# Grid values of a decoder's cross attention: one addition and one store for both halves of a tile

## The chip, the cores and the metric

The kernel runs on one core of a Trainium2 chip. The metric is device time in microseconds, the median of several executions. Five engines work beside each other, each on its own list of instructions: TensorE (PE in the profile; its weight loads are PEld), VectorE (DVE), ScalarE (ACT), GpSimd (POOL) and SyncE (SP, which here only starts transfers). They wait for each other by semaphores. A letter q behind an engine's name (DVEq) stands for its sequencer, which runs register arithmetic, waits and jumps.

## What is computed

One layer of a decoder on 32 batches of 256 tokens of 256 features: linear attention, cross attention with 16 heads, and a mixture of eight experts, each with a residual and a layer norm. The part around the change is the cross attention. Its keys and values come from two sources: 256 rows of a side input, and 77 rows of a "grid" per batch (ctx in the reference):

```python
k = keys @ Wk.T + bk
gk = key_grid @ Wgk.T + bgk
k_new = jnp.concatenate([k, gk], axis=1)
v = values @ Wv.T + bv
gv = key_grid @ Wgv.T + bgv
v_new = jnp.concatenate([v, gv], axis=1)
att = jnp.einsum('bhqd,bhdk->bhqk', q, k_new) * scale
att = jax.nn.softmax(att, axis=-1)
out = jnp.einsum('bhqk,bhkd->bhqd', att, v_new)
```

## The kernel before

The program has four blocks, one behind the other: `prepare`, `attention_and_router`, `experts`, `combine`.

`prepare` computes gk and gv of all 32 batches and writes them to DRAM, and meanwhile loads every weight and splits it into a high and a low half (a product is then three matmuls). The 2464 grid rows are worked in six groups of up to 462 (`GROUPS`). In a group there are eight key tiles (128 features by 462 rows) and, in steps of 128 rows, up to four value tiles (128 rows by 1024 features). A value tile is computed in two halves of 512 features, one bank of PSUM each, so there are 44 halves. TensorE takes key tiles and value halves in turn (`keys`, `values`, from L257 on). VectorE adds the bias to each half, from PSUM into one of four buffers `gv_out` (L354), after two waits: that the products are there (`gv_full`) and that the buffer's last store has landed (`gv_stored`, from the fifth half on). SyncE stores each half (L244). After every fourth half VectorE also makes the low half of one piece of a weight (L339), and SyncE loads the next piece.

`attention_and_router` runs one period per batch. Its list is the same for all engines (`periods`, L527): some periods are written out, the middle ones are one loop, the last ones are written out again. On TensorE, ScalarE, GpSimd and SyncE the loop covers batches 1 to 30; on VectorE batch 1 is written out as well and the loop covers batches 2 to 30 (`first=2`, L1198), so VectorE passes through its loop 29 times and jumps back 28 times. A period goes through eight head pairs j; in each, TensorE makes four score tiles (L705), VectorE masks them (L1002, in the order of the heads m = 0 to 3), ScalarE exponentiates (L892), GpSimd and VectorE weigh them (L1238, L1013), TensorE transposes (L728) and multiplies by the values (L741).

```python
def periods(eng, period, first=1):
    for p in range(-1, first):
        period(p)
    with eng.Fori(first, B - 1) as p:
        period(p)
    period(B - 1)
    period(B)
```

Each engine's instructions stand in one list in the order of the program: what `prepare` gives it comes in front of what its loop gives it.

Of the kernel before, what the change touches and what calls it, by code (L numbers as in the profile page):

```python
# [15 lines left out]
ALU = mybir.AluOpType  # L16
ACT = mybir.ActivationFunctionType
AX = mybir.AxisListType
F32 = mybir.dt.float32
# [6 lines left out]
P = 128  # L26
# [6 lines left out]
XF = XH * DK  # L33
PAIRS = XH // 2
# [15 lines left out]

RING = 2
OUTS = 4
GROUP = 6 * G
GROUPS = [(c, min(GROUP, B * G - c)) for c in range(0, B * G, GROUP)]
CHAIN = 10
# [31 lines left out]
def wait(eng, sem, value):  # L87

    if not isinstance(value, int) or value > 0:
        eng.wait_ge(sem, value)  # L90
# [20 lines left out]
def decoder_kernel(nc, io):  # L111
    with ExitStack() as keep:
        def dram(name, shape):
            return nc.dram_tensor(name, shape, F32, kind="Internal").ap()

        x2_dram = dram("x2_dram", [B, P, TT, C])
        slots_dram = dram("slots_dram", [E * CAP, C])
        rows_dram = dram("rows_dram", [E * CAP, C])


        consts = keep.enter_context(nc.sbuf_tensor("consts", [P, 3 * P + NL + E], F32))
        weight = keep.enter_context(nc.sbuf_tensor("weight", [P, TILES], F32))
        gather_at = keep.enter_context(nc.sbuf_tensor("gather_at", [P, TILES], I32))
        half_pow = keep.enter_context(nc.sbuf_tensor("half_pow", [P, TT], F32))
        gk_dram = dram("gk_dram", [PAIRS, P, B * G])
        gv_dram = dram("gv_dram", [B * G, XF])
        with ExitStack() as w:
            def sb(name, shape, dt=F32):
                return w.enter_context(nc.sbuf_tensor(name, shape, dt))

            def split(name, shape):
                return sb(name + "_hi", shape, F32R), sb(name + "_lo", shape, F32R)

            def sems(name):
                return [w.enter_context(nc.semaphore(f"{name}{i}")) for i in range(OUTS)]

            weights = Weights(
                wqkv=split("wqkv", [P, KC, 3 * C]), wproj=sb("wproj", [P, KC, C]), wq=split("wq", [P, KC, XF]),
                wk=split("wk", [P, KC, XF]), wv=split("wv", [P, KC, XF]), wo=split("wo", [P, PAIRS, C]),
                wgate=sb("wgate", [P, KC, E]), col_bias=sb("col_bias", [P, 3, PAIRS]),  # L140
                row_bias=sb("row_bias", [P, 4, C]), gk_out=sb("gk_out", [P, OUTS, GROUP]),
                gv_out=sb("gv_out", [P, OUTS, 512]), gk_stored=sems("gk_stored"), gv_stored=sems("gv_stored"))
            prepare(nc, io, consts, weights, gk_dram, gv_dram)
            attention_and_router(nc, io, consts, weights, weight, gather_at, half_pow, x2_dram, slots_dram, gk_dram,
                                 gv_dram)
        experts(nc, io, consts, slots_dram, rows_dram)
        combine(nc, io, weight, gather_at, half_pow, x2_dram, rows_dram)


def prepare(nc, io, consts, weights, gk_dram, gv_dram):  # L150
# [6 lines left out]
    with ExitStack() as ctx:  # L157
# [17 lines left out]
        gk_bias = sb("gk_bias", [P, PAIRS])  # L175
        bv_rows = sb("bv_rows", [P, PAIRS, P])
        gk_ps = [ctx.enter_context(nc.psum_tensor(f"gk_ps{i}", [P, 512], F32)) for i in range(OUTS)]
        gv_ps = [ctx.enter_context(nc.psum_tensor(f"gv_ps{i}", [P, 512], F32)) for i in range(OUTS)]
        staged = [sem(f"staged{i}") for i in range(STAGES)]
        stage_rounded, stage_split = sem("stage_rounded"), sem("stage_split")  # L180
        ctx_loaded = [sem(f"ctx_loaded{i}") for i in range(2)]
# [16 lines left out]

        def value_tiles():

            return [(g, t, rows, c0 + t, i) for g, (c0, size) in enumerate(GROUPS) for t, rows in token_tiles(size)
                    for i in range(2)]

        def piece_after(n):

            return first + n // 4 if n % 4 == 3 and first + n // 4 < len(stages) else None

        @block.sync
        def _(sp):
            def load_piece(n):  # L210
                wait(sp, stage_split, n - STAGES + 1)
                src = stages[n][0]
                sp.dma_start(stage[:, n % STAGES, 0:src.shape[-1]], src).then_inc(staged[n % STAGES], 16)

            def load_group(g):
                c0, size = GROUPS[g]
                wait(sp, ctx_split, g - 1)
                batches = slice(c0 // G, (c0 + size) // G)
                for k in range(KC):
                    sp.dma_start(ctx_in[:, g % 2, k, 0:size].rearrange("p (b n) -> p b n", n=G),  # L220
                                 io["f_t"][batches, :, k, S:NK].rearrange("b p n -> p b n")
                                 ).then_inc(ctx_loaded[g % 2], 16)

            load_group(0)
            load_piece(0)
            load_piece(1)
            for dst, name in ((weights.col_bias, "col_bias"), (v_bias, "v_bias")):
                sp.dma_start(dst[:, :, :], io[name]).then_inc(biases_loaded, 16)
            load_piece(2)
            load_piece(3)  # L230
            load_group(1)
            sp.dma_start(consts[:, :], io["consts"]).then_inc(weights_loaded, 16)
            for n in range(first, first + STAGES):
                load_piece(n)
            for dst, name in whole:
                sp.dma_start(dst[:, :, :], io[name]).then_inc(weights_loaded, 16)
            group = 0
            for n, (g, t, rows, token, i) in enumerate(value_tiles()):
                if g > group:
                    group = g  # L240
                    if g + 1 < len(GROUPS):
                        load_group(g + 1)
                sp.wait_ge(gv_ready, n + 1)
                sp.dma_start(gv_dram[token:token + rows, i * 512:i * 512 + 512],  # L244
                             weights.gv_out[0:rows, n % OUTS, :]).then_inc(weights.gv_stored[n % OUTS], 16)
                piece = piece_after(n)
                if piece is not None and piece + STAGES < len(stages):
                    load_piece(piece + STAGES)

        @block.tensor  # L250
        def _(pe):
# [7 lines left out]
            def part(w, cols):  # L259
                return [h[:, :, cols] for h in w]  # L260
# [4 lines left out]
                products(gk_ps[n % OUTS][:, 0:size], part(wgk, slice(j * P, j * P + P)), part(ctx_t[g % 2], slice(0, size))  # L265
                         ).then_inc(gk_full, 1)

            def values(n, g, t, rows, i):
                wait(pe, gv_ready, n - OUTS + 1)
                products(gv_ps[n % OUTS][0:rows, :], part(ctx_t[g % 2], slice(t, t + rows)),  # L270
                         part(wgv, slice(i * 512, i * 512 + 512))).then_inc(gv_full, 1)

            tiles = value_tiles()
            done = 0
            for g in range(len(GROUPS)):
                pe.wait_ge(ctx_split, g + 1)
                if g == 0:
                    pe.wait_ge(stage_split, KC)
                for j in range(PAIRS):
                    keys(PAIRS * g + j, g, j)  # L280
                    if g == 0 and j == 0:
                        pe.wait_ge(stage_split, first)
                    if done < len(tiles) and tiles[done][0] == g:
                        _, t, rows, _, i = tiles[done]
                        values(done, g, t, rows, i)
                        done += 1
            pe.wait_ge(stage_split, len(stages))
            pe.wait_ge(weights_loaded, 16 * (len(whole) + 1))
# [15 lines left out]
        def _(act):  # L304
# [15 lines left out]
            for n in range(n_gk):  # L320
# [5 lines left out]
                               bias=gk_bias[:, j:j + 1]).then_inc(gk_ready, 1)  # L326
                if n > 0:
                    store(n - 1)
                piece = piece_after(n)
                if piece is not None:  # L330
                    round_piece(piece)
            store(n_gk - 1)
# [2 lines left out]
        def _(dve):  # L335
# [12 lines left out]
            split_piece(2)  # L348
            split_piece(3)
            dve.wait_ge(biases_ready, 2)  # L350
            for n, (g, t, rows, token, i) in enumerate(value_tiles()):
                dve.wait_ge(gv_full, n + 1)
                wait(dve, weights.gv_stored[n % OUTS], 16 * (n // OUTS))
                dve.tensor_tensor(weights.gv_out[0:rows, n % OUTS, :], gv_ps[n % OUTS][0:rows, :],  # L354
                                  gv_bias[0:rows, i * 512:i * 512 + 512], ALU.add).then_inc(gv_ready, 1)
                piece = piece_after(n)
                if piece is not None:
                    split_piece(piece)
            for i in range(2):
# [9 lines left out]
        def _(pool):  # L369
            for g, (c0, size) in enumerate(GROUPS):  # L370
                pool.wait_ge(ctx_loaded[g % 2], 16 * KC * (g // 2 + 1))
                if g >= 2:
                    pool.wait_ge(gk_full, PAIRS * (g - 1))
                    pool.wait_ge(gv_full, PAIRS * (g - 1))
                stand(pool, p_stood)
                src = ctx_in[:, g % 2, :, 0:size]
                hi, lo = (h[:, :, 0:size] for h in ctx_t[g % 2])
# [5 lines left out]
def attention_and_router(nc, io, consts, weights, weight, gather_at, half_pow, x2_dram, slots_dram, gk_dram, gv_dram):  # L383

    with ExitStack() as ctx:
# [150 lines left out]
        def _(sp):  # L536
# [79 lines left out]
            n_gk, n_gv = grid_tiles()  # L616
            for i in range(OUTS):
                sp.wait_ge(weights.gk_stored[i], 16 * len(range(i, n_gk, OUTS)))
                sp.wait_ge(weights.gv_stored[i], 16 * len(range(i, n_gv, OUTS)))
            load_x(0)  # L620
            sp.wait_ge(pool_zeros, 1)
            slot_rows = slots_dram.rearrange("(n p t) c -> n p (t c)", p=P, t=TT)
# [704 lines left out]
def token_tiles(size):  # L1327

    return [(t, min(P, size - t)) for t in range(0, size, P)]


def grid_tiles():

    return len(GROUPS) * PAIRS, sum(2 * len(token_tiles(size)) for _, size in GROUPS)


def half(i):
# [444 lines left out]
```

## Time and profile before

| | us |
|---|---|
| median of 3 executions | 2815.47 (2813.52 to 2815.55) |
| the profiled execution, its own time | 2815.32 |
| its span, from the first to the last instruction | 2813.1 |
| `prepare` | 0 to 146 |
| first periods, written out | 146 to 313.6 |
| TensorE's loop from the end of its first pass to its last jump | 313.6 to 2395.9 |
| last periods, experts, combine | 2395.9 to 2813.1 |

All times in rows of the trace count from the start of the span. "[idle before <- releaser]" at a row's end says how long the engine had been idle and which event came last; "issue" means that the profile shows nothing that it waited for.

### The profile page before, as it was taken

To read this page: it belongs to the slowest core of one execution; us is meant where nothing else is said; L and a number is where in the kernel's file an instruction comes from. 1 tells how busy PE (TensorE), PEld (TensorE's weight loads), DVE (VectorE), ACT (ScalarE), POOL (GpSimd) and SP (SyncE) were. 2 spreads that over 40 slices of the span, in tenths; PEclk is the share of its full clock that TensorE was granted. 3 is DMA by queue.
4 is the path that set the end of the run, shared out by engine and by line. 5 is a ranking of instruction groups with operands and counts; after the bars stand their busy time and mean duration, and the time that the engine had idled before them with its cause. 6 is when DMAs were issued, how large, how long until landed. Compare 5 with 4: busy or idle time off the path is not lost. (4 is left out here: it accounts for less than half of the span.)

```text
span 2813.1 us, 65728 instructions
## 1 busy us (share of the span) xinstructions
PE 2561.1 (91%) x17680; PEld 2013.3 (72%) x17680; DVE 1731.2 (62%) x6432; ACT 1696.9 (60%) x4624; POOL 1419.2 (50%) x1429
## 2 busy tenths in 40 slices
PE   7979999999999999999999999999999999959920
PEld 6867777777777777777777777777777777649920
DVE  3446666666666666666666666666666666535556
ACT  3336666666666666666666666666666666636623
POOL 1135555555555555555555555555555555510057
PEclk9989999999999999999999999999999999979965
DMA  8531111111111111111111111111111111033146
GB/s 260 195 106 44 43 43 40 43 43 42 42 41 42 38 43 42 42 40 38 41 40 40 41 40 40 39 39 40 39 40 37 33 36 38 19 153 136 67 148 218
DMA packets 135835, 179.52 MB, mean 64 GB/s; under 512 B 56452, under 2 KB 79375, under 8 KB 133469
## 3 DMA queue, kind: packets, MB, share of 16 engines
q1 hardware_dynamic: 122588, 155.30, 18.3%
q0 software_dynamic: 6144, 12.37, 1.5%
q10 hardware_dynamic: 6912, 10.10, 1.0%
q14 instruction: 167, 1.36, 0.2%
q8 instruction: 24, 0.39, 0.1%
HBM read 128.38 MB, written 53.74 MB: 65 GB/s over the span
## 5 line engine op out<-in xcount | busy, mean ns | idle before, releaser
L1238 POOL TENSOR_SCALAR prob<-prob,inv_total 128x333 f32<-128x333 f32 x512 | 586.2, 1145 | 846.6 <-DVE inv_total L1008 846.5
L1002 DVE CUSTOM_DVE_ANT_0 masked<-score,mask_add 128x333 f32<-128x333 f32 x1024 | 479.4, 502 | 622.7 <-PE score L705 467.5
L892 ACT ACTIVATE prob<-masked,low 128x333 f32<-128x333 f32 x1024 | 576.9, 566 | 327.0 <-DVE low L1002 326.6
L899 ACT ACTIVATE prob_t<-prt 128x384 f32<-128x384 f32 x1024 | 475.9, 494 | 287.7 <-PE prt L728 286.0
L728 PE MATMUL prt<-consts,prob 128*128 128x128 f32 x3072 | 467.7, 275 | 20.3 <-POOL prob L1238 19.9
L741 PE MATMUL score<-prob_t,v_s 128*64 128x256 f32 (+1 forms) x3072 | 388.6, 388 | 34.1 <-DVE low L1002 33.4
L728 PEld LDWEIGHTS prt<-consts,prob 128*128 128x128 f32 x3072 | 353.8, 141 | 51.7 <-POOL prob L1238 30.4
L705 PE MATMUL score<-k_s,q_s 64*128 64x333 f32 x2048 | 360.3, 468 | 0.0
L741 PEld LDWEIGHTS score<-prob_t,v_s 128*64 128x64 f32 (+1 forms) x3072 | 198.8, 136 | 144.2 <-issue 39.6
L1212 POOL TENSOR_SCALAR mask_add<-mask_in 128x1024 bf16<-128x1024 uint8 x256 | 272.6, 1065 | 21.6
L1013 DVE TENSOR_SCALAR prob<-prob,inv_total 128x333 f32<-128x333 f32 x512 | 258.6, 505 | 18.2
L705 PEld LDWEIGHTS score<-k_s,q_s 64*128 64x128 f32 x2048 | 178.2, 186 | 89.4 <-issue 42.8
L1008 DVE RECIPROCAL inv_total<-total 128x1 f32<-128x1 f32 x1024 | 161.8, 158 | 84.2 <-ACT prob L892 84.0
L892 ACT ACTIVATION_READ_ACCUMULATOR prob<-masked,low 128x1 f32 x1024 | 192.6, 188 | 0.0
L1632 POOL DMA_INDIRECT got<-rows_dram,at x64 | 66.9, 1045 | 226.0 <-DVE at L1669 213.0
L639 PEld LDWEIGHTS proj<-x_t_hi,wq_hi 128*128 128x128 f32 x512 | 95.8, 187 | 118.1 <-issue 117.1
L639 PE MATMUL o_proj<-wo_hi,o_t_hi 128*128 128x256 f32 x512 | 167.1, 326 | 10.9 <-DVE o_t_lo L1018 10.8
L639 PE MATMUL proj<-x_t_hi,wq_hi 128*128 128x256 f32 x512 | 171.0, 334 | 0.7 <-DVE x_t_lo L1069 0.7
L639 PE MATMUL proj<-f_t_hi,wk_hi 128*128 128x256 f32 x512 | 165.9, 324 | 0.0
L639 PE MATMUL proj<-f_t_hi,wk_lo 128*128 128x256 f32 x512 | 144.2, 282 | 0.0
L639 PE MATMUL o_proj<-wo_hi,o_t_lo 128*128 128x256 f32 x512 | 144.0, 281 | 0.0
L639 PE MATMUL proj<-f_t_lo,wk_hi 128*128 128x256 f32 x512 | 144.0, 281 | 0.0
(197 smaller groups left out, 5756.7 us busy)
## 6 DMA issues: line engine op xcount, KB each, us to landing
mask_in<-in_mask SPq DMA_DIRECT2D x128, 256.0 KB, 2.7
v_s<-gv_dram SPq DMA_DIRECT2D x64, 154.0 KB
k_s<-gk_dram SPq DMA_DIRECT2D x256, 38.5 KB, 1.8
gk_dram<-gk_out ACTq DMA_DIRECT2D x40, 231.0 KB, 3.1
gv_dram<-gv_out SPq DMA_DIRECT2D x32, 256.0 KB, 3.7
x_t_in<-in_x_t SPq DMA_DIRECT2D x32, 256.0 KB, 2.7
f_t_in<-in_f_t SPq DMA_DIRECT2D x32, 256.0 KB, 3.9
x_in<-in_x SPq DMA_DIRECT2D x32, 256.0 KB, 3.8
```

Source lines behind the costliest of these rows:

```text
L639: mm = pe.matmul(out, x[:, k], y[:, k], start=first and at == 0, stop=last and at == n - 1, **how)
L705: pe.matmul(score[m][:, 0:NK], q_s[half(i), j % RING, t * P:t * P + P], k_s[half(i), j % RING, :], start=True, stop=True).then_inc(score_f ...
L728: mm = pe.transpose(prt[m % 2][:, k * P:k * P + P], prob[:, m, k * P:k * P + P], ident)
L741: mm = pe.matmul(score[0][half(i), 0:S], v_s[0:rows, k, h * DK:h * DK + DK], prob_t[0:rows, i, k, :], start=(k == 0), stop=(k == 2))
L892: act.activation(prob[:, m, 0:NK], masked[:, m, :], ACT.Exp, bias=low[:, c:c + 1], scale=-1.0, accum_out=total[:, c:c + 1]).then_inc(prob_ ...
L899: act.activation(prob_t[:, i, :, t * P:t * P + P], prt[m % 2][:, 0:PW].rearrange("p (k q) -> p k q", k=3), ACT.Copy).then_inc(prob_t_ready, 1)
L1002: dve.tensor_tensor_reduce(masked[:, m, :], score[m][:, 0:NK], mask_add[:, c % (4 * RING), :], -SCALE, 3e38, ALU.add, ALU.min, low[:, c:c ...
L1008: dve.reciprocal(inv_total[:, c:c + 1], total[:, c:c + 1]).then_inc(inv_ready, 1)
L1013: dve.tensor_scalar(prob[:, m, 0:NK], prob[:, m, 0:NK], inv_total[:, c:c + 1], None, ALU.mult).then_inc(dve_weighted, 1)
L1212: pool.tensor_scalar(mask_add[:, slot:slot + 4, 0:S], mask_in[:, u % 2, half_at:half_at + 4, :], MASKED, 1.0, ALU.mult, ALU.mult).then_inc ...
L1238: pool.tensor_scalar(prob[:, m, 0:NK], prob[:, m, 0:NK], inv_total[:, c:c + 1], None, ALU.mult).then_inc(pool_weighted, 1)
L1632: pool.indirect_dma_start(out=got[:, i, t, :], out_offset=None, in_=rows_dram, in_offset=bass.IndirectOffsetOnAxis(ap=at[:, i, t:t + 1], a ...
```

## The change

Both halves of a value tile go into one PSUM tile over two banks (`gv_ps`, now 1024 wide, two of them). TensorE makes two key tiles, then both halves of a value tile. VectorE adds the bias to all 1024 features in one instruction, and SyncE stores them in one transfer of 512 KB. `gv_out` has two buffers of 1024 in place of four of 512. VectorE waits no longer for `gv_stored`; TensorE does, before it starts the products of the tile after next, which VectorE's next use of the buffer waits for. So 44 additions become 22, and the 40 waits of VectorE for a store go: 62 instructions fewer in front of VectorE's loop. TensorE's list gets 20 waits longer in front of its loop, SyncE's has 22 stores fewer. GpSimd waits for half as many `gv_full`.

```diff
+VOUTS = 2
...
-                gv_out=sb("gv_out", [P, OUTS, 512]), gk_stored=sems("gk_stored"), gv_stored=sems("gv_stored"))
+                gv_out=sb("gv_out", [P, VOUTS, XF]), gk_stored=sems("gk_stored", OUTS), gv_stored=sems("gv_stored", VOUTS))
...
-        gv_ps = [ctx.enter_context(nc.psum_tensor(f"gv_ps{i}", [P, 512], F32)) for i in range(OUTS)]
+        gv_ps = [ctx.enter_context(nc.psum_tensor(f"gv_ps{i}", [P, XF], F32)) for i in range(VOUTS)]
...
-        def piece_after(n):
+        def piece_after(n, every):
 
-            return first + n // 4 if n % 4 == 3 and first + n // 4 < len(stages) else None
+            return first + n // every if n % every == every - 1 and first + n // every < len(stages) else None
...
-                sp.dma_start(gv_dram[token:token + rows, i * 512:i * 512 + 512],
-                             weights.gv_out[0:rows, n % OUTS, :]).then_inc(weights.gv_stored[n % OUTS], 16)
-                piece = piece_after(n)
+                sp.dma_start(gv_dram[token:token + rows, :], weights.gv_out[0:rows, n % VOUTS, :]
+                             ).then_inc(weights.gv_stored[n % VOUTS], 16)
+                piece = piece_after(n, 2)
...
-            def values(n, g, t, rows, i):
-                wait(pe, gv_ready, n - OUTS + 1)
-                products(gv_ps[n % OUTS][0:rows, :], part(ctx_t[g % 2], slice(t, t + rows)),
-                         part(wgv, slice(i * 512, i * 512 + 512))).then_inc(gv_full, 1)
+            def values(n, g, t, rows):
+                wait(pe, gv_ready, n - VOUTS + 1)
+                wait(pe, weights.gv_stored[n % VOUTS], 16 * (n // VOUTS))
+                for i in range(2):
+                    cols = slice(i * 512, i * 512 + 512)
+                    mm = products(gv_ps[n % VOUTS][0:rows, cols], part(ctx_t[g % 2], slice(t, t + rows)), part(wgv, cols))
+                mm.then_inc(gv_full, 1)
...
-                    if done < len(tiles) and tiles[done][0] == g:
-                        _, t, rows, _, i = tiles[done]
-                        values(done, g, t, rows, i)
+                    if j % 2 == 1 and done < len(tiles) and tiles[done][0] == g:
+                        _, t, rows, _ = tiles[done]
+                        values(done, g, t, rows)
...
                 dve.wait_ge(gv_full, n + 1)
-                wait(dve, weights.gv_stored[n % OUTS], 16 * (n // OUTS))
-                dve.tensor_tensor(weights.gv_out[0:rows, n % OUTS, :], gv_ps[n % OUTS][0:rows, :],
-                                  gv_bias[0:rows, i * 512:i * 512 + 512], ALU.add).then_inc(gv_ready, 1)
-                piece = piece_after(n)
+                dve.tensor_tensor(weights.gv_out[0:rows, n % VOUTS, :], gv_ps[n % VOUTS][0:rows, :], gv_bias[0:rows, :],
+                                  ALU.add).then_inc(gv_ready, 1)
+                piece = piece_after(n, 2)
...
-                    pool.wait_ge(gv_full, PAIRS * (g - 1))
+                    pool.wait_ge(gv_full, PAIRS // 2 * (g - 1))
```

VectorE's list in `prepare`, from the last piece of the weight wgv on, before (a bracket names the semaphores that an instruction, or a wait in front of it, waits for):

```order
L339 TENSOR_TENSOR wgv_lo<-stage,wgv_hi 128x1024 [waits stage_rounded] x2
L354 TENSOR_TENSOR gv_out<-gv_ps0,gv_bias 128x512 [waits gv_full,biases_ready]
L354 TENSOR_TENSOR gv_out<-gv_ps1,gv_bias 128x512 [waits gv_full]
L354 TENSOR_TENSOR gv_out<-gv_ps2,gv_bias 128x512 [waits gv_full]
L354 TENSOR_TENSOR gv_out<-gv_ps3,gv_bias 128x512 [waits gv_full]
L339 TENSOR_TENSOR wqkv_lo<-stage,wqkv_hi 128x768 [waits stage_rounded]
L354 TENSOR_TENSOR gv_out<-gv_ps0,gv_bias 128x512 [waits gv_stored0,gv_full]
```

and the same place after the change:

```order
L342 TENSOR_TENSOR wgv_lo<-stage,wgv_hi 128x1024 [waits stage_rounded] x2
L356 TENSOR_TENSOR gv_out<-gv_ps0,gv_bias 128x1024 [waits gv_full,biases_ready]
L356 TENSOR_TENSOR gv_out<-gv_ps1,gv_bias 128x1024 [waits gv_full]
L342 TENSOR_TENSOR wqkv_lo<-stage,wqkv_hi 128x768 [waits stage_rounded]
L356 TENSOR_TENSOR gv_out<-gv_ps0,gv_bias 128x1024 [waits gv_full]
```

Four additions between two pieces of a weight have become two of twice the width, and the wait for `gv_stored` is gone from VectorE.

TensorE's list at the fifth key tile of the first group, before:

```order
L255 MATMUL gk_ps0<-ctx_t0_hi,wgk_lo 128x462
L255 MATMUL gv_ps0<-wgv_hi,ctx_t0_hi 128x512 [waits gv_ready]
L255 MATMUL gv_ps0<-wgv_lo,ctx_t0_hi 128x512
L255 MATMUL gv_ps0<-wgv_hi,ctx_t0_lo 128x512
L255 MATMUL gv_ps0<-wgv_hi,ctx_t0_hi 128x512
L255 MATMUL gv_ps0<-wgv_lo,ctx_t0_hi 128x512
L255 MATMUL gv_ps0<-wgv_hi,ctx_t0_lo 128x512
L255 MATMUL gk_ps1<-ctx_t0_hi,wgk_hi 128x462 [waits gk_ready]
```

and at the sixth after it:

```order
L255 MATMUL gk_ps1<-ctx_t0_hi,wgk_lo 128x462
L255 MATMUL gv_ps0<-wgv_hi,ctx_t0_hi 128x512 [waits gv_stored0,gv_ready]
L255 MATMUL gv_ps0<-wgv_lo,ctx_t0_hi 128x512
L255 MATMUL gv_ps0<-wgv_hi,ctx_t0_lo 128x512
L255 MATMUL gv_ps0<-wgv_hi,ctx_t0_hi 128x512
L255 MATMUL gv_ps0<-wgv_lo,ctx_t0_hi 128x512
L255 MATMUL gv_ps0<-wgv_hi,ctx_t0_lo 128x512
L255 MATMUL gv_ps0<-wgv_hi,ctx_t0_hi 128x512
```

Twelve matmuls of a value tile now stand behind twelve of two key tiles, and the first of them waits for a store.

## Rows read from the trace of the kernel before

**Rows 1.** The page: busy time of each engine, share of the span, instructions.

```profile
PE 2561.1 (91%) x17680; PEld 2013.3 (72%) x17680; DVE 1731.2 (62%) x6432; ACT 1696.9 (60%) x4624; POOL 1419.2 (50%) x1429
```

**Rows 2.** Stretches: length, busy time (instructions) of PE, PEld, DVE, ACT, POOL; clock, DMA.

```profile
0.00:146.00 146.00, 129.12 (x592) 105.98 (x592) 53.63 (x64) 43.46 (x63) 17.15 (x17) 1.00 0.67 219
313.60:2395.90 2082.30, 2024.88 (x14387) 1567.24 (x14386) 1360.90 (x5337) 1356.84 (x3887) 1187.15 (x1189) 1.00 0.14 40
```

**Rows 3.** Jumps at the end of a pass, by engine: durations, first and last start.

```profile
L530 PEldq COMPARE_BRANCH  x30: 83/215/234, 313.6 to 2395.9; - x30
L530 DVEq COMPARE_BRANCH  x29: 55/63/72, 383.9 to 2396.4; - x29
```

**Rows 4.** Stretches as in Rows 2: TensorE's second pass, and one of the later passes.

```profile
313.60:383.36 69.76, 69.54 (x499) 54.07 (x498) 46.81 (x185) 46.72 (x135) 41.12 (x41) 1.00 0.16 44
1030.60:1102.60 72.00, 69.83 (x499) 54.04 (x498) 46.91 (x185) 46.79 (x135) 40.94 (x41) 1.00 0.15 42
```

**Rows 5.** Waits of TensorE from 1030.6 to 1102.6: total, times, longest.

```profile
PE score L741 <- DVE low L1002: 1.3, 1, 1.3
PE prt L728 <- POOL prob L1238: 0.7, 1, 0.7
```

**Rows 6.** Waits of VectorE over the whole span.

```profile
DVE masked L1002 <- issue: 103.7, 58, 3.7
```

**Rows 7.** VectorE in order of time around a jump: start, duration, instruction, idle before.

```profile
1246.42 0.16 DVE L1136 SCALAR_TENSOR_TENSOR weight<-rank,p_top 128x2 f32 x1
1250.03 0.51 DVE L1002 CUSTOM_DVE_ANT_0 masked<-score,mask_add 128x333 f32<-128x333 f32 x1 [3.44 <-issue]
...
1252.52 0.50 DVE L1002 CUSTOM_DVE_ANT_0 masked<-score,mask_add 128x333 f32<-128x333 f32 x1 [1.55 <-ACT prob L892]
```

**Rows 8.** The same instructions where VectorE enters its loop for the first time.

```profile
315.73 0.51 DVE L1002 CUSTOM_DVE_ANT_0 masked<-score,mask_add 128x333 f32<-128x333 f32 x1 [1.88 <-PE score L705]
...
316.87 0.50 DVE L1002 CUSTOM_DVE_ANT_0 masked<-score,mask_add 128x333 f32<-128x333 f32 x1 [0.20 <-issue]
```

**Rows 9.** VectorE later in the pass of Rows 7.

```profile
1280.11 1.09 DVE L990 TENSOR_SCALAR tok<-x,r_mv,r_rstd 128x256 f32<-128x256 f32 x2 [0.38 <-issue]
...
1312.42 0.51 DVE L1002 CUSTOM_DVE_ANT_0 masked<-score,mask_add 128x333 f32<-128x333 f32 x1 [0.17 <-issue]
```

**Rows 10.** The loop's line from 1244 to 1252: jump, and first instruction of the next pass.

```profile
L530 DVEq COMPARE_BRANCH  x1: 63/63/63, 1246.7 to 1246.7; - x1
...
L530 ACTq COMPARE_BRANCH  x1: 45/45/45, 1247.5 to 1247.5; - x1
...
L530 ACTq FUSED_REGOPS  x1: 50/50/50, 1247.7 to 1247.7; - x1
L530 DVEq FUSED_REGOPS  x1: 63/63/63, 1249.6 to 1249.6; - x1
```

**Rows 11.** Instruction queue, packets, MB, share: in the loop (313.6 to 2395.9).

```profile
q14 instruction: 143, 1.17, 0.2%
```

**Rows 12.** The same queue in one pass (1102.6 to 1174.3), and the page's whole-span row of q8.

```profile
q14 instruction: 5, 0.04, 0.2%
...
q8 instruction: 24, 0.39, 0.1%
```

**Rows 13.** The same queue from 1246.5 to 1249.0, in the pass of Rows 7.

```profile
q14 instruction: 1, 0.01, 0.9%
```

**Rows 14.** `prepare`, groups of VectorE: count, busy us, mean ns, idle before; then its store waits.

```profile
L354 DVE TENSOR_TENSOR gv_out<-gv_ps,gv_bias 128x512 f32<-128x512 f32 x32 | 22.1, 690 | 48.1 <-PE gv_ps L255 48.1
...
L345 DVE TENSOR_TENSOR gv_bias<-v_bias 128x1024 f32<-128x1024 f32 x1 | 1.2, 1227 | 0.3 <-DMA v_bias<-in_v_bias 0.3
...
L90 DVEq EVENT_SEMAPHORE  x40: 21/21/21, 28.8 to 130.6; - x40
```

**Rows 15.** One addition of `prepare` in order of time; and the landing of the 44 stores.

```profile
47.35 0.69 DVE L354 TENSOR_TENSOR gv_out<-gv_ps,gv_bias 128x512 f32<-128x512 f32 x1 [1.96 <-PE gv_ps L255]
...
DMA to landing us min/median/max: 2.0/3.7/6.7
```

More of the change, by code:

```diff
@@ L132, in split, with sems @@
                 return sb(name + "_hi", shape, F32R), sb(name + "_lo", shape, F32R)
-            def sems(name):
-                return [w.enter_context(nc.semaphore(f"{name}{i}")) for i in range(OUTS)]
+            def sems(name, n):
+                return [w.enter_context(nc.semaphore(f"{name}{i}")) for i in range(n)]
             weights = Weights(
@@ L199, in value_tiles @@
         def value_tiles():
-            return [(g, t, rows, c0 + t, i) for g, (c0, size) in enumerate(GROUPS) for t, rows in token_tiles(size)
-                    for i in range(2)]
-        def piece_after(n):
-            return first + n // 4 if n % 4 == 3 and first + n // 4 < len(stages) else None
+            return [(g, t, rows, c0 + t) for g, (c0, size) in enumerate(GROUPS) for t, rows in token_tiles(size)]
+        def piece_after(n, every):
+            return first + n // every if n % every == every - 1 and first + n // every < len(stages) else None
         @block.sync
@@ L237, in _ @@
             group = 0
-            for n, (g, t, rows, token, i) in enumerate(value_tiles()):
+            for n, (g, t, rows, token) in enumerate(value_tiles()):
                 if g > group:
@@ L328, in _ @@
                     store(n - 1)
-                piece = piece_after(n)
+                piece = piece_after(n, 4)
                 if piece is not None:
@@ L350, in _ @@
             dve.wait_ge(biases_ready, 2)
-            for n, (g, t, rows, token, i) in enumerate(value_tiles()):
+            for n, (g, t, rows, token) in enumerate(value_tiles()):
                 dve.wait_ge(gv_full, n + 1)
-                wait(dve, weights.gv_stored[n % OUTS], 16 * (n // OUTS))
-                dve.tensor_tensor(weights.gv_out[0:rows, n % OUTS, :], gv_ps[n % OUTS][0:rows, :],
-                                  gv_bias[0:rows, i * 512:i * 512 + 512], ALU.add).then_inc(gv_ready, 1)
-                piece = piece_after(n)
+                dve.tensor_tensor(weights.gv_out[0:rows, n % VOUTS, :], gv_ps[n % VOUTS][0:rows, :], gv_bias[0:rows, :],
+                                  ALU.add).then_inc(gv_ready, 1)
+                piece = piece_after(n, 2)
                 if piece is not None:
@@ L618, in _ @@
                 sp.wait_ge(weights.gk_stored[i], 16 * len(range(i, n_gk, OUTS)))
-                sp.wait_ge(weights.gv_stored[i], 16 * len(range(i, n_gv, OUTS)))
+            for i in range(VOUTS):
+                sp.wait_ge(weights.gv_stored[i], 16 * len(range(i, n_gv, VOUTS)))
             load_x(0)
@@ L1332, in grid_tiles @@
 def grid_tiles():
-    return len(GROUPS) * PAIRS, sum(2 * len(token_tiles(size)) for _, size in GROUPS)
+    return len(GROUPS) * PAIRS, sum(len(token_tiles(size)) for _, size in GROUPS)
 def half(i):
```

## The prediction

> **What bounds the kernel now.** Read the busy times first [rows 1]: TensorE is busy 91% of the span, no other engine over 62%. Then ask where TensorE is not busy. In `prepare` it works 129.12 of 146.00 us, and in the loop 2024.88 of 2082.30 us at a granted clock of 1.00, which is 2.4 GHz [rows 2]. So 57 us of the loop are idle on the engine that sets the pace, about 2 us in each pass.
>
> The next view shows that these 2 us are not in every pass. TensorE's second pass, from 313.60 to 383.36, took 69.76 us with 69.54 busy; a later one took 72.00 with 69.83 busy [rows 4]. The work is the same (x499 matmuls, x185 instructions of VectorE), only the idle time differs. TensorE's jumps stand at 313.6 and 2395.9 [rows 3], so the 28 passes after the second take (2395.9 - 383.36) / 28 = 71.88 us on average, 2.12 more than the second.
>
> What happens in those 2.12 us? In the slow pass TensorE waits 1.3 us for VectorE's masked scores and 0.7 us for GpSimd's weighed ones [rows 5]; these are the first results of VectorE in a new pass, or what follows from them. VectorE in turn is late for no reason that the profile can name: before the first masking of a pass it sits idle for 3.44 us with "issue" behind it [rows 7]. Over the span there are 103.7 us of this in 58 places [rows 6], and 28 of the 58 are such places. VectorE jumps at 1246.7 and its next instruction, a register operation, starts at 1249.6, 2.9 us later; ScalarE, on the same loop, jumps at 1247.5 and goes on at 1247.7 [rows 10]. When VectorE came into its loop for the first time, without a jump, there was no such stop: it waited 1.88 us for scores, as it should [rows 8]. That first entry belongs to the 69.76 us pass.
>
> The transfers explain it. The instruction queue q14 moves 143 packets while the loop runs, 1.17 MB, so 8 KB each [rows 11]; five in one pass [rows 12], three in the first pass, and 28 x 5 + 3 = 143. One of them comes between 1246.5 and 1249.0, during the stop [rows 13]. They are VectorE's program being fetched again. Counting every record of VectorE, waits and register operations included, a pass has 309 instructions. The stops within the pass lie at the 12th (the 1.55 us before the third masking, put down to ScalarE, which was long done [rows 7]), at the 140th and at the 268th [rows 9]: 128 instructions apart. So the program comes in pieces of 8 KB with 128 instructions, of 64 bytes each, and the loop lies on four of them: 11 + 128 + 128 + 42 instructions. The fifth packet is the piece behind the loop, asked for ahead. When the jump comes, the first piece is gone; it is fetched (stop one), and after 11 instructions the second is missing too (stop two).
>
> ScalarE's pass has 270 records, more than two pieces, so it lies on three at least. None of the five packets is left for it, and its jump costs 0.2 us [rows 10]. So such a memory holds at least three pieces and, with the one asked for ahead, presumably four.
>
> **The change part by part.** *VectorE's place in its program.* 22 additions and all 40 waits [rows 14] leave the list in front of the loop. The loop moves 62 instructions towards the front, over fixed piece borders: 11 + 62 = 73 instructions now lie on its first piece, then 128, then 108. That is three pieces and one ahead, where it was four and one ahead. This is ScalarE's case, so nothing is fetched again and both stops go. Every pass should then be like the second one: 28 x 2.12 = **59.3 us less**. Bounds from the rows nearest: at the least the two waits of TensorE go, 28 x 2.0 = 56 us [rows 5]; at the most every pass shrinks to its busy time, 28 x (71.88 - 69.54) = 65.5 us [rows 4]. A jump that hits still costs some 0.2 us on VectorE, which the second pass did not have. I cost it at nothing, because VectorE had 1.88 us to spare there [rows 8]; without that cover it is 28 x 0.2 = 5.6 us. What is late next: nothing within reach, TensorE is then busy in 69.54 of 69.76 us, and VectorE in only 46.81 [rows 4].
>
> *One wide addition.* Two additions of 690 ns become one of between 1.23 us (the addition of 1024 elements outside PSUM) and 1.38 us (twice 690) [rows 14]. VectorE is not the bound in `prepare`: it waits 1.96 us for TensorE before each half [rows 15]. Cost: 0.
>
> *Order on TensorE.* The matmuls are the same, and key tiles two in a row have four banks as before. Cost: 0.
>
> *The wait for the store, now on TensorE.* Behind it is everything that TensorE does in `prepare`. An addition and the next are 0.69 + 1.96 = 2.65 us apart [rows 15], which is TensorE's time for a key tile and a half. A whole tile with its two key tiles is 5.3 us. Tile n + 2 starts two such steps minus its own products after tile n ends: 2 x 5.3 - 2.65 = 7.95 us. Of these the addition takes up to 1.38, which leaves 6.6 us for the store. Stores of half the size land 2.0 to 6.7 us after issue, 3.7 in the median [rows 15]. A store of 512 KB has the bytes of two halves, the second of which today is issued about 0.6 us earlier; so it should land within 6.7 + 0.6 = 7.3 us. At worst TensorE loses 0.7 us at the first tile of each of five groups, when context and weights are being loaded: 3.5 us. At best 0, and I take 0, since the median is far from 6.6. SyncE's stores stand in the same places between its loads, half as many, so no load comes later than by the longer addition. GpSimd's wait for `gv_full` counts the same products.
>
> **Sum.** The profiled execution took 2815.32, as good as the median of 2815.47. 2815.3 - 59.3 = **2756 us**. Own range: 2815.3 - 65.5 = 2750, to 2815.3 - 56 + 5.6 + 3.5 = 2768; I put the low end at 2749.
>
> **Rivals.**
>
> *One stop stays (2777 us).* The memory could hold fewer pieces on VectorE than I infer from ScalarE. Then the head of the loop is still gone at each jump, but the first piece now has 73 instructions, time enough to fetch the second, and only stop two goes. Today the third masking starts 2.49 us after the first [rows 7]; at the first entry 1.14 us [rows 8]. That is 28 x 1.35 = 38 us less. Against it: ScalarE's jump of 0.2 us. The Trainium skill has a rule of this kind: the page "Runtime: NRT & Kernel Launch", section "Instruction fetch mechanics", says that most engines hold 32 KiB of program in just two blocks of 16 KiB, and that a taken branch out of these stalls. By that rule the loop would miss its head at every jump before and after, and the sum would stay near 2815. The trace agrees with the stall but not with the block: packets here are of 8 KB [rows 11].
>
> *The loop's place does not matter (2815 us).* The front part gets shorter, but the loop's borders stay where they are, say because the list is laid out anew behind `prepare`. Then only `prepare` changes, by 0 to 3.5 us. Against it: counted from VectorE's first record, its packets come at every 128th instruction through `prepare`, the written-out periods and into the loop.
>
> *TensorE's loop falls out of its memory (2836 us, slower).* TensorE's list is 20 waits longer in front of its loop. Its program comes in 24 packets of 16 KB in queue q8, 0.39 MB [rows 12], none of them while its loop runs. At 64 bytes these are 256 instructions; a pass has 1121 records and lies on five or six pieces. If the 20 push it from five to six, and its memory does not hold that, TensorE itself stops at each jump, with nothing to cover it. Priced by VectorE's stop of 2.9 us less its normal jump [rows 10]: 28 x 2.85 = 80, so 2756 + 80. It decides if the pass now ends less than 20 instructions behind a border, 20 in 256 or 8%, and no spare piece is held, which no row shows; I give half.
>
> **How the numbers follow.** Forecast 0.81, one stop stays 0.07, the place does not matter 0.06, TensorE's loop 0.04, others 0.02. A measurement of this kernel can tell about 0.2% (5.6 us) from no change. Faster: 0.81 + 0.07, less than 0.01 of the rest, 0.88. Same: 0.07, with half of the others. Slower: 0.05, likewise. The forecast's own range leaves out just under 2 in 10, so it is the range: 2749 to 2768.
>
> **What would show it.** Right: q14 drops from 143 packets in the loop to a handful; the 28 idles of about 3.5 us before the first masking are gone, so "issue" before masking falls to a few us; VectorE's jump takes 0.2 us; TensorE's waits for masked and weighed scores vanish and its jumps are 69.8 us apart; 22 additions of 1.2 to 1.4 us. Wrong: five packets a pass again, packets in q8 during the loop, or an idle of TensorE before value products put down to the stores of `gv_dram`.

## The result, and the profile after

| | before | after |
|---|---|---|
| median of 4 executions each | 2814.49 us (2813.01 to 2815.55) | 2747.52 us (2744.66 to 2751.15) |
| ratio, 95% interval | | 0.9763 (0.9746 to 0.978) |
| the profiled execution, its own time | 2815.32 us | 2747.69 us |
| its span | 2813.1 us | 2745.9 us |

The change is faster by 67.0 us. The forecast was 2756, with 2749 to 2768 as its range: the sign and the mechanism came out as said, the time lies 1.5 us below the range. The place and the size of every difference follow below.

First the busy times on the page of the kernel after, which answer to [rows 1]:

```profile
PE 2553.2 (93%) x17680; PEld 2018.1 (73%) x17680; DVE 1703.4 (62%) x6410; ACT 1692.0 (62%) x4624; POOL 1430.1 (52%) x1429
```

VectorE has 22 counted instructions less (the 40 waits were never counted as busy), and TensorE's share rose because the span shrank. Next come the stretches of the kernel after, in the columns of [rows 2]: `prepare`, TensorE's loop, its second pass, the pass after that, and a stretch as long as a pass in the part of the loop where the slow pass of [rows 4] lay (it begins 8.7 us behind a jump).

```profile
0.00:146.00 146.00, 128.60 (x592) 105.54 (x592) 46.30 (x42) 43.40 (x63) 20.43 (x17) 1.00 0.65 219
315.41:2328.50 2013.09, 2012.97 (x14387) 1569.52 (x14385) 1340.89 (x5337) 1351.73 (x3887) 1195.34 (x1189) 1.00 0.14 41
315.41:385.05 69.64, 69.52 (x499) 54.12 (x498) 46.30 (x185) 46.50 (x135) 41.38 (x41) 1.00 0.14 42
385.05:454.50 69.45, 69.45 (x499) 54.16 (x498) 46.23 (x185) 46.65 (x135) 41.21 (x41) 1.00 0.14 44
1018.41:1087.80 69.39, 69.39 (x498) 54.10 (x497) 46.24 (x184) 46.60 (x135) 41.20 (x42) 1.00 0.14 42
```

The loop has the same 14387 matmuls as in [rows 2], but takes 2013.09 us in place of 2082.30, and TensorE is idle for 0.12 us of it in place of 57.4. A later pass no longer takes more time than the second one; it is even a little shorter. The jumps on the loop's line, now L532, give the mean: (2328.5 - 385.05) / 28 = 69.41 us a pass, against 71.88 [rows 3].

The transfers of the instruction queue in that loop answer to [rows 11], and the whole-span row of q8 to [rows 12]:

```profile
q14 instruction: 2, 0.02, 0.0%
```

```profile
q8 instruction: 24, 0.39, 0.1%
```

143 packets of 8 KB have become 2. VectorE's own waits over the whole span answer to [rows 6]. This is the one row of masking that is left:

```profile
DVE masked L1005 <- PE score L708: 564.7, 256, 6.2
```

"issue" is gone: the first masking of every head pair, 256 of them, now waits for scores, where 228 did before. Around one jump, the loop's line on VectorE, as in [rows 10], and then VectorE in order of time, as in [rows 7]:

```profile
L532 DVEq COMPARE_BRANCH  x2: 56/56/56, 1218.4 to 1287.8; - x2
L532 DVEq FUSED_REGOPS  x2: 62/62/63, 1218.6 to 1288.1; - x2
```

```profile
385.18 0.16 DVE L1139 SCALAR_TENSOR_TENSOR weight<-rank,p_top 128x2 f32 x1
387.19 0.51 DVE L1005 CUSTOM_DVE_ANT_0 masked<-score,mask_add 128x333 f32<-128x333 f32 x1 [1.85 <-PE score L708]
...
388.77 0.50 DVE L1005 CUSTOM_DVE_ANT_0 masked<-score,mask_add 128x333 f32<-128x333 f32 x1
```

The jump's successor starts 0.2 to 0.3 us after it, not 2.9. The idle before the first masking is 1.85 us and has a cause, the scores: this is the 1.88 us of the first entry [rows 8]. The third masking starts without a stop.

TensorE's waits over the span, the rows that answer to [rows 5]; the wait for scores behind VectorE's `low` is left once, where over the span before it came 29 times and took 33.4 us:

```profile
PE o_proj L642 <- DVE o_t_lo L1021: 4.3, 3, 1.9
PE prt L731 <- POOL prob L1241: 1.8, 5, 0.5
PE score L744 <- DVE low L1005: 0.3, 1, 0.3
```

In `prepare`, the wide addition and its store, answering to [rows 14, 15]:

```profile
L356 DVE TENSOR_TENSOR gv_out<-gv_ps,gv_bias 128x1024 f32<-128x1024 f32 x16 | 19.6, 1224 | 54.8 <-PE gv_ps L255 54.8
```

```profile
DMA to landing us min/median/max: 2.9/3.2/6.5
```

The addition takes 1.224 us, the low end of what was estimated (1.23 to 1.38). The 22 larger stores land after 3.2 us in the median and 6.5 at worst, inside the 6.6 that were there. TensorE has no wait for them in any row.

Where the 67.3 us of the two spans lie, by the jumps of the two traces and the start of the first score matmul:

| stretch | before, us | after, us | difference |
|---|---|---|---|
| start to the first score matmul of the periods | 180.05 | 181.87 | +1.8 |
| the second pass | 69.77 | 69.64 | -0.1 |
| the 28 later passes | 28 x 71.875 | 28 x 69.41 | -69.0 |

These rows leave less than 0.1 us for all the rest. The +1.8 us at the front is not VectorE's `prepare`, whose last instruction started at 144.87 us in place of 145.23. It lies in the short stretch behind, 160 to 182 us, in which TensorE is idle for 8 of 22 us: of the kernel before, then of the one after,

```profile
160.00:182.00 22.00, 13.95 (x67) 10.63 (x68) 7.24 (x22) 4.01 (x8) 4.62 (x5) 0.77 0.32 101
```

```profile
160.00:182.00 22.00, 14.09 (x51) 10.89 (x50) 6.18 (x17) 3.27 (x7) 4.62 (x5) 0.69 0.30 91
```

The granted clock is 0.77 before and 0.69 after: TensorE was at 1.2 GHz for 10.2 us of it before and for 13.6 after, and as busy did 51 matmuls in place of 67. That the change does this is not shown: the first score matmul comes at 183.25 us in `after_again`, the same kernel, and at 182.26 and 180.20 us in `after_v20` and `after_v20_again`, one kernel too, so traces of one kernel differ here by 1.4 to 2.1 us.

### The profile page after: what moved, and what is told of

Its sections match the earlier page's. It is cut to its first block and busy times, and to the rows that moved or that the text cites. A ratio compares the mean times of both kernels' runs of the same rounds, so it can differ in the third digit from the quotient of the medians.

```text
span 2745.9 us, 65663 instructions
## 1 busy us (share of the span) xinstructions
PE 2553.2 (93%) x17680; PEld 2018.1 (73%) x17680; DVE 1703.4 (62%) x6410; ACT 1692.0 (62%) x4624; POOL 1430.1 (52%) x1429
## 5 line engine op out<-in xcount | busy, mean ns | idle before, releaser
L1241 POOL TENSOR_SCALAR prob<-prob,inv_total 128x333 f32<-128x333 f32 x512 | 593.6, 1159 | 773.0 <-DVE inv_total L1011 773.0
L1016 DVE TENSOR_SCALAR prob<-prob,inv_total 128x333 f32<-128x333 f32 x512 | 237.5, 464 | 18.1
L888 ACT ACTIVATE v_s<-score 128x512 f32<-128x512 f32 x128 | 76.5, 597 | 127.8 <-PE score L642 127.8
```

Source lines behind the costliest of these rows:

```text
L888: act.activation(v_s[:, t, cols], score[k][:, :], ACT.Copy).then_inc(v_ready, 1)
L1016: dve.tensor_scalar(prob[:, m, 0:NK], prob[:, m, 0:NK], inv_total[:, c:c + 1], None, ALU.mult).then_inc(dve_weighted, 1)
L1241: pool.tensor_scalar(prob[:, m, 0:NK], prob[:, m, 0:NK], inv_total[:, c:c + 1], None, ALU.mult).then_inc(pool_weighted, 1)
```

## The experiments

All but the repeats shift a loop against its pieces and change nothing else. The edit is a semaphore `pad` that nobody waits for, and n instructions that add to it, spread over the tiles of `prepare` in the list of one engine. The first one is shown in full, the others by their line.

### The loop's place alone

`after_v62` gives the changed kernel back its 62 instructions on VectorE; `before_v66` moves the loop of the kernel before by 66 (11 + 128 - 66 = 73 on the first piece, as after the change) and leaves its narrow additions, its waits and its 44 stores.

```diff
+        pad = sem("pad")
         block = ctx.enter_context(nc.Block())
...
                 piece = piece_after(n, 2)
                 if piece is not None:
                     split_piece(piece)
+                for _ in range(62 * (n + 1) // 22 - 62 * n // 22):
+                    dve.sem_inc(pad, 1)
```

```diff
+                for _ in range(66 * (n + 1) // 44 - 66 * n // 44):
+                    dve.sem_inc(pad, 1)
```

> The changed kernel with 62 empty instructions (each adds 1 to a semaphore that nobody waits for) spread over VectorE's part of the preparation, so that its loop lies where it lay before. Theory (the loop's place over the pieces of its program): five packets a pass in the instruction queue again, VectorE stops 3.5 us before the first masking of each pass, passes of 71.9 us, 2814 to 2818 us in all. Rival (the wide addition and store are the gain): stays at 2747 us.

> The kernel before, with 66 empty instructions spread over VectorE's part of the preparation: its loop moves 66 places back, which over pieces of 128 is the place that it has in the changed kernel. Theory: two or three packets in the whole loop, passes of 69.4 us, 2745 to 2750 us. Rival (what is gained comes from the 22 additions, stores and 40 waits that went): stays at 2814 us, or a few us above it for 66 more instructions.

Measured: `after_v62` 2819.61 us (2815.64 to 2822.21, 10 runs) against 2818.34 of the kernel before on that chip, ratio 1.0005 (0.9995 to 1.0015); 71.93 us a pass. `before_v66` 2748.17 us (2745.84 to 2751.08, 4 runs), ratio 0.9753 (0.9737 to 0.977); 69.43 a pass. The waits of VectorE over the span and the instruction queue in the loop, of `after_v62`:

```profile
DVE masked L1008 <- issue: 105.1, 58, 4.0
```

```profile
q14 instruction: 143, 1.17, 0.2%
```

and of `before_v66`, whose queue shows 2 packets and whose only row of masking is

```profile
DVE masked L1005 <- PE score L708: 562.5, 256, 4.8
```

`after_v62` lies 1.6 us above its expected range, as the kernel before does by 0.3 us on that chip. So the two halves of the change part cleanly. All of the gain is the loop's place: 66 empty instructions bring it to the kernel before, and 62 take it from the changed one, with the 58 stops of [rows 6] back in full. The wide addition, the wide store and the wait on TensorE are worth nothing that can be measured: `before_v66` and the change, with the same place, differ by 0.65 us in the median, and their ratios, 0.9753 and 0.9763, lie in each other's interval; `after_v62` and the kernel before, with the other place, are the same to within 0.15%.

### How many pieces are held: three places on the border

```diff
+                for _ in range(20 * (n + 1) // 22 - 20 * n // 22):
+                    dve.sem_inc(pad, 1)
```

`after_v20` has this line, `after_v40` and `after_v22` the same with 40 and 22. By the count the loop's 309 instructions then lie as 53 + 128 + 128, 33 + 128 + 128 + 20 and 51 + 128 + 128 + 2.

> The changed kernel with 20 empty instructions on VectorE in front of its loop: 53 + 128 + 128 instructions, the loop just fits on three pieces. Theory: nothing is fetched in the loop after its first pass, 2744 to 2751 us. Rival (the gain falls off with each place that the loop moves back): a third of the gain is lost, some 2769 us.

> The changed kernel with 40 empty instructions on VectorE in front of its loop: 33 + 128 + 128 + 20, four pieces again, but with 33 instructions on the first. Theory: five packets a pass, one stop at the jump (some 3.5 us before the first masking) and none at the second piece, which is fetched while the 33 run: 1.35 us a pass better than two stops, 2777 to 2785 us. Rival (any four pieces cost the same): 2815 us. Rival (a longer first piece hides it): 2747 us.

> The changed kernel with 22 empty instructions on VectorE in front of its loop, two more than after_v20: by the count the loop lies as 51 + 128 + 128 + 2, its last two instructions on a fourth piece. Theory (held are three pieces and the one asked for ahead, exactly): entering the fourth piece asks for a fifth, which takes the place of the loop's first; so 143 packets of q14 in the loop, VectorE's jump some 3 us, one stop a pass as in after_v40 and no second one, since 51 instructions are longer than those 33: 70.3 to 70.6 us a pass, 2774 to 2784 us. Rival (what decides is how much of the loop lies on the fourth piece, or the count is off by a few instructions): two instructions too many change nothing, 2 packets, 69.3 us a pass, 2743 to 2750 us.

| | place | us, median (range, runs) | ratio, 95% | q14 in the loop | later pass, us |
|---|---|---|---|---|---|
| `after_v20` | 53+128+128 | 2745.11 (2743.71 to 2745.28, 4) | 0.9741 (0.9724 to 0.9757) | 2 | 69.30 |
| `after_v40` | 33+128+128+20 | 2778.44 (2776.16 to 2779.49, 4) | 0.9858 (0.9841 to 0.9874) | 143 | 70.48 |
| `after_v22` | 51+128+128+2 | 2823.17 (2813.38 to 2829.49, 10) | 1.0032 (1.002 to 1.0043) | 142 | 72.13 |

`after_v20` and `after_v40` came as the theory said. In `after_v20` the second and the later passes are equal, and TensorE is busy for all of them; its second pass and a later one:

```profile
315.76:385.05 69.29, 69.29 (x499) 54.13 (x498) 46.33 (x185) 46.64 (x135) 41.41 (x41) 1.00 0.15 43
1008.80:1078.10 69.30, 69.30 (x498) 54.14 (x498) 46.26 (x184) 46.65 (x135) 41.25 (x41) 1.00 0.14 43
```

In `after_v40` one stop a pass is back. VectorE's row and TensorE's row of waits over the span:

```profile
DVE masked L1008 <- issue: 105.5, 57, 3.9
```

```profile
PE score L747 <- DVE low L1008: 31.7, 29, 1.5
```

The 33 instructions on the first piece last long enough for the second to arrive (0.34 us more than in `after_v20` are left at that border), so GpSimd's weighed scores are in time again (2.1 us of waiting over the span for them, 19.9 before).

`after_v22` has two instructions more than `after_v20` and takes 78 us longer (on another chip, where the kernel before took 4 us less). That it refetches at all settles the count to within two instructions, and the rival with it. But its price was missed: expected 2774 to 2784, measured 2823, even 0.3% slower than the kernel before. Two things in its trace make the difference. First, the stop is longer. VectorE in order of time behind a jump, of `after_v22` and of `after_v40`:

```profile
1045.44 0.51 DVE L1008 CUSTOM_DVE_ANT_0 masked<-score,mask_add 128x333 f32<-128x333 f32 x1 [4.44 <-issue]
```

```profile
1026.09 0.51 DVE L1008 CUSTOM_DVE_ANT_0 masked<-score,mask_add 128x333 f32<-128x333 f32 x1 [3.47 <-issue]
```

From the jump to the next instruction it is 3.6 us in place of 3.0. In the 2 us behind that jump two packets of q14 start, in `after_v40` one:

```profile
q14 instruction: 2, 0.02, 3.6%
```

```profile
q14 instruction: 1, 0.01, 1.0%
```

The border now lies two instructions ahead of the jump, so the piece behind the loop, as it seems, is asked for just ahead of the loop's head. In the 28 passes the first of the two packets starts 0.7 to 0.95 us after the jump (in `after_v40` 0.1 to 1.7 us before it). The second one starts no later than the head does in `after_v40`, some 1.2 us after the jump, but takes 0.78 us in the median in place of 0.34. That is 0.44 of the 0.6 us; the rest is not located, and that the two packets hinder each other is likely, not shown. Against `after_v20` a pass is longer by 3.37 us at the jump and 0.26 at the last border, less the 1.57 us that VectorE had to spare at its first and a later wait: 2.06, and most passes take 71.35. Second, TensorE's clock falls in some passes. Its stretches of two passes, one after the other, with the same wait of 2.0 us for VectorE in each:

```profile
531.84:603.19 71.35, 69.38 (x499) 54.17 (x498) 46.25 (x185) 46.60 (x135) 41.21 (x41) 1.00 0.14 42
603.19:677.65 74.46, 72.51 (x499) 56.07 (x498) 46.34 (x185) 46.95 (x135) 41.20 (x41) 0.95 0.14 41
```

The mean granted clock of the second is 0.95, since 1.2 GHz was granted for 6.8 us of it, and it is busy 3.1 us longer. Such falls come in 10 of the 28 passes, throughout the loop, and make (72.13 - 71.35) x 28 = 22 us. Each begins within 0.6 us of the end of the wait for VectorE, and yet in 18 passes a wait of the same length, 1.91 to 2.16 us, is followed by none. The kernel before, which idles as long in a pass but in two waits of 1.3 and 0.7 us [rows 5], has a clock of 1.00 all through its loop. `after_v62`, with the same two waits, shows one fall in its loop, at 897.2 us, and it comes right behind the longest wait there, 1.72 us (the others are at most 1.54). So each fall that the traces show in this loop follows one of the longer waits, but no run changes the wait alone.

### The same memory on ScalarE and on TensorE

`after_s60` puts 60 empty instructions in front of ScalarE's loop, whose 270 then lie as 8 + 128 + 128 + 6; `after_t64` puts 64 in front of TensorE's.

```diff
+                for _ in range(60 * (n + 1) // 48 - 60 * n // 48):
+                    act.sem_inc(pad, 1)
```

```diff
+                        for _ in range(64 * done // 22 - 64 * (done - 1) // 22):
+                            pe.sem_inc(pad, 1)
```

> The changed kernel with 60 empty instructions in ScalarE's part of the preparation: ScalarE's pass of 270 instructions moves from 68 + 128 + 74 to 8 + 128 + 128 + 6, four pieces. Theory (the same memory of four pieces on ScalarE): five packets a pass in the instruction queue, a jump of some 2.8 us on ScalarE in place of 0.2, and 0.5 to 2 us a pass lost on TensorE, 2760 to 2805 us. Rival (ScalarE's memory is larger): two or three packets in the loop, 2747 us.

> The changed kernel with 64 empty instructions in TensorE's part of the preparation, so that the end of TensorE's pass crosses a border of its pieces (16 KB, 256 instructions) and its loop lies on six in place of five. Theory (its memory holds at least seven): no packet in the queue q8 during the loop, 2747 us, at most 3 us more for the preparation. Rival (it holds six): packets in q8 in each pass and a stop of TensorE at each jump, 2820 us or more.

`after_s60`: 2790.7 us (2790.18 to 2791.22, 2 runs), ratio 0.99 (0.9882 to 0.9918); 70.93 us a pass, and 147 packets of q14 in the loop. The loop's line on ScalarE in three passes, and its waits over the span:

```profile
L535 ACTq COMPARE_BRANCH  x3: 45/45/45, 954.7 to 1097.0; - x3
L535 ACTq FUSED_REGOPS  x3: 50/50/50, 957.4 to 1099.6; - x3
```

```profile
PE prt L734 <- ACT prob_t L905: 32.8, 30, 1.3
```

Over all passes ScalarE's jump now costs 2.4 to 3.1 us in place of 0.2, VectorE's stays below 0.3, and TensorE waits for the probabilities that ScalarE writes. So [rows 10] were read rightly: ScalarE was quick before only because its loop lay on three pieces.

`after_t64`: 2748.69 us (2748.29 to 2749.09, 2 runs), ratio 0.9751 (0.9733 to 0.9769); 69.42 us a pass, as in the change. In the loop's 2013 us the queue of TensorE's program shows one packet:

```profile
q8 instruction: 1, 0.02, 0.0%
```

One packet, once: as expected, the end of the loop crossed a border, so that the piece behind was fetched, and then everything stayed. This takes the ground from the rival of a TensorE that stops at each jump, with three times the shift that the change makes.

### The change and the best place once more

> The changed kernel once more, beside the next one on the same chip: 2744 to 2751 us, TensorE's passes 69.41 us.

> The changed kernel with 20 empty instructions on VectorE, as before: its piece borders lie at the 54th and 182nd instruction of a pass, in place of the 74th and 202nd. Theory (a border that falls where TensorE waits for VectorE costs 0.11 us in each pass, one that falls into a wait of VectorE costs nothing): 28 x 0.11 = 3.1 us less than the changed kernel of the same call. Rival (the two differ by chance, as their clocks in the first periods do): within 1 us of it, or above.

`after_again` 2748.28 us (2744.66 to 2751.12, 5 runs), 0.9749 (0.9735 to 0.9762); `after_v20_again` 2746.05 (2742.63 to 2748.14, 5 runs), 0.9745 (0.9731 to 0.9758). The ranges overlap, so of the whole times only the direction can be told (2.2 us); the passes, 69.415 and 69.295, differ by 0.12 as they did at first, 28 x 0.12 = 3.4 us. `after_v20` is the version that beats both kernels, by that little.

## Why the prediction was right, and where it was off

*VectorE's program is refetched, and 62 instructions fewer stop that.* Right, and shown: `before_v66` and `after_v62` by the place alone, `after_v20` against `after_v22` to within two instructions. "At least three pieces and, with the one asked for ahead, presumably four" can be said more firmly now. The changed loop's two packets start at 336.0 and 363.6 us, as VectorE comes to its second and third piece for the first time. What is asked for there is the piece ahead, so they are the third piece and the one behind the loop, and none is fetched after them: four pieces stay, and `after_v22`, which with the one ahead needs five, fetches again. The rule of the Trainium skill that was weighed against it ("Runtime: NRT & Kernel Launch", "Instruction fetch mechanics": two blocks of 16 KiB) agrees in the whole size, four pieces of 8 KB. It does not agree in the division: the packets have 8 KB and come singly, one at each border, 128 instructions apart. A loop on three of these pieces jumps back in 0.2 to 0.3 us, on VectorE as on ScalarE.

*The gain: "28 x 2.12 = 59.3 us less".* This is the step that failed, by its size: a later pass gained 2.47 us (71.875 - 69.41), not 2.12. The model, the second pass of 69.76 us, was not free of the fault. It had no jump behind it, but VectorE still came over the borders of its pieces for the first time, and stopped at each: in that pass of the kernel before,

```profile
345.44 1.09 DVE L990 TENSOR_SCALAR tok<-x,r_mv,r_rstd 128x256 f32<-128x256 f32 x2 [0.38 <-issue]
...
377.73 0.50 DVE L1002 CUSTOM_DVE_ANT_0 masked<-score,mask_add 128x333 f32<-128x333 f32 x1 [0.17 <-issue]
```

These are the stops of [rows 9], there in every pass. The prediction had named them to find the borders, and then carried them along in its model pass. By the records of VectorE, set beside those of `after_v20`, the borders at 11, 140 and 268 cost VectorE 0.34, 0.36 and 0.23 us; TensorE's pass is 69.77 with them and 69.29 without. After the change one of them is left, 0.12 us behind the 73rd instruction, and with it TensorE's pass is 0.11 us over that of `after_v20`. So 28 x (69.76 - 69.41) = 9.8 us came on top, 1.8 us at the front, which no run ties to the change, went the other way, and 59.3 + 9.8 - 1.8 = 67.3 is the difference of the spans. A row of the trace of before told of it: TensorE waited for `o_t_lo` behind VectorE 32 times,

```profile
PE o_proj L639 <- DVE o_t_lo L1018: 10.8, 32, 1.9
```

0.2 us in the second pass as well as in later ones; after the change it is 4.3 us, 3 times. In the window of [rows 5], too, it is a third row, which those rows leave out:

```profile
PE o_proj L639 <- DVE o_t_lo L1018: 0.2, 1, 0.2
```

So "what is late next: nothing within reach" was wrong as well: the stops at the later borders were within reach and went with the change.

*The upper bound, "28 x (71.88 - 69.54) = 65.5".* Broken by the same pass. It took the busy time of TensorE for a floor, but that time went from 69.54 to 69.39 to 69.30 in the second pass before, a later pass after, and `after_v20`, with the same matmuls at the same clock. A matmul's end is modelled, so a short stop can hide inside "busy". The Trainium skill warns of it ("Trainium Kernel Development and Optimization", "Performance Expectations"): matmul busy time is a bad measure of how close a kernel is to its bound, because matmuls are pipelined. The 0.24 us between 69.54 and 69.30 agree with it.

*A jump that hits costs nothing.* Right: 0.2 to 0.3 us on VectorE, inside the 1.85 us for which it waits for scores; TensorE has no row of waits in that pass.

*The wide addition, the order on TensorE and the wait for the store cost nothing.* Right, by `before_v66`, which has none of the three and takes the same time; 3.5 us had been allowed for the store.

*The rivals.* "One stop stays (2777 us)" didn't happen, but `after_v40` made it happen, and its 2778 is the price worked out from the third masking's start. "The loop's place does not matter" fell with `after_v62`. TensorE's loop stayed in its memory even with 64 more. The side on which the change could have gone wrong was another one that the prediction did not price: a place like that of `after_v22`, slower than before by 0.3%, which a change in front of the loop could have hit as well.

## What to carry to other kernels

Where an engine on a loop is late just behind its jump for no reason that the profile can name, look at the instruction queue in that stretch, and count the records of a pass against the size of a packet: a loop that fits has to lie well, and instructions in front of it move it. Test this by a few dozen empty instructions in front of the loop before any other theory; here the place alone was worth 78 us out of 2745, and the arithmetic that was saved nothing that could be measured. And a pass that serves as the model for the others must be searched for what it still has of the fault, with an upper bound that does not rest on busy time.

## What was not expected

- Two instructions can cost 78 us: 2745 us with the loop's last instruction at the end of a third piece, 2823 with two on a fourth. The loop that lies worst is not the one with most on its fourth piece (42, with 11 on the first, 2814 us; 20, with 33, 2778; 2, with 51, 2823).
- A border can cost time even where nothing is refetched: set beside `after_v20`, VectorE loses 0.12 us in each pass at the one after 73 instructions and 0.35 there in its first pass, and nothing that shows at those after 53, 181 and 201.
- In `after_v22` a wait of 2.0 us in one stretch goes with falls of TensorE's clock from 2.4 to 1.2 GHz within the loop (22 us in all), while in the kernel before 1.3 and 0.7 us in a pass leave it at 2.4 GHz. In `after_v62`, which has the loop of the kernel before, one wait of 1.72 us goes with one such fall. No run tests it, and the cause stays open.
